# Rotated queries and keys interleaved over the partitions, one copy per half stack, and another order of the exchange's quarters

### Which function is being tuned?

```python
x = L0_attn_x                                  # (2, 1024, 128), float32
xn = _layernorm(x)
# attention: 16 heads of 64, keys and values from a latent of 64
q = einsum('bsd,qd->bsq', xn, wq)              # split into heads
k = einsum('bsl,ql->bsq', xn @ w_kv_down.T, w_k_up)
q = q * cos + _rotate_half(q) * sin            # the same for k
scores = einsum('bhsd,bhtd->bhst', q, k) / sqrt(64) + causal
out = einsum('bhst,bhtd->bhsd', softmax(scores), v)
attn = einsum('bsq,dq->bsd', out, wo)
return x + attn + _ffn(xn)                     # 16 experts, 4 chosen, and a shared one
```

### Which lines change?

The weights `wq` and `w_kup` are handed over with their rows in another order, so that after the projection `roped` holds the two pairs of heads on alternate partitions: partition 64a + 2j + p is row j of head a of pair p. The table of angles follows that order. A half stack is then one copy, from every second partition of `roped` with both rotary halves into all 128 partitions of the stack: partition 64a + 2j + t. Queries and keys have the same order of rows, so their product is the same. The whole first stacks are two copies each. The exchange issues its quarters in the order 0, 2, 1, 3.

```diff
-STACK = 16 * 4
+STACK = 16
         def halves(bank, t):
-            return ps[:, bank, :].rearrange("p (g h t j) -> p t g h j", g=2, h=4, t=2)[:, t]
+            return ps[:, bank, :].rearrange("p (g t m) -> p t g m", g=2, t=2)[:, t]
         def quad_rows(weights, t):
-            return weights.rearrange("p (g t) (h j) -> p t g h j", t=2, h=4)[:, t]
+            return weights.rearrange("p (g t) m -> p t g m", t=2)[:, t]
...
             def stack(n, p):
-                for a in range(2):
-                    for t in range(2):
-                        head, at = 2 * p + a, HD * a + HALF * t
-                        sp.dma_start(qk[p][at:at + HALF, :, :],
-                                     roped[n % 2][HALF * head:HALF * head + HALF, :, t, :]).then_inc(in_first[p], 16)
+                for q in range(2):
+                    sp.dma_start(qk[p][:, q, :], roped[n % 2][bass.ds(p, HD, step=2), q]).then_inc(in_first[p], 16)
...
-                for qi in range(4):
+                for qi in (0, 2, 1, 3):
                     sp.dma_start(fastT[s][:, qi], zig[k % ZIGS][32 * qi:32 * qi + 32]).then_inc(in_fast[s], 16)
...
             def stack_half(n, p, q):
-                for a in range(2):
-                    for t in range(2):
-                        head, at = 2 * p + a, HD * a + HALF * t
-                        sp.dma_start(qk[p][at:at + HALF, q, :],
-                                     roped[n % 2][HALF * head:HALF * head + HALF, q, t, :]).then_inc(in_qk[p], 16)
+                sp.dma_start(qk[p][:, q, :], roped[n % 2][bass.ds(p, HD, step=2), q]).then_inc(in_qk[p], 16)
...
-                        pe.wait_ge(in_first[p], STACK)
+                        pe.wait_ge(in_first[p], 2 * STACK)
...
-    rope = np.ascontiguousarray(np.tile(rope, (4, 1, 1)))
+    rope = np.ascontiguousarray(rope[np.arange(P) // 2 % HALF])
+
+    def by_quad(rows):
+
+        return rows.reshape(QUADS, 2, 2, 2, HALF, -1).transpose(0, 3, 2, 4, 1, 5).reshape(rows.shape)
...
-        "x": L0_attn_x, "wq": L0_attn_wq, "w_down": L0_attn_w_kv_down, "w_kup": L0_attn_w_k_up,
+        "x": L0_attn_x, "wq": by_quad(np.asarray(L0_attn_wq)), "w_down": L0_attn_w_kv_down, "w_kup": by_quad(np.asarray(L0_attn_w_k_up)),
```

More of the change, by code:

```diff
@@ L870, in rotate @@
                         if n == 2:
-                            pool.wait_ge(in_first[p], STACK)
+                            pool.wait_ge(in_first[p], 2 * STACK)
                         else:
```

### What does the profiler show before the change?

One profiled execution on the slowest core, in us unless ns is written; L12 is line 12 of the kernel. 1 busy time (PEld: TensorE's weight loads), 2 busy tenths in 40 slices (PEclk: granted clock), 3 DMA queues, 4 the chain that ended last, 5 costly groups with the idle time before them and its releaser, 6 DMA issues.

```text
span 575.6 us, 12317 instructions
## 1 busy us (share of the span) xinstructions
PE 494.1 (86%) x4395; PEld 347.9 (60%) x4402; DVE 416.3 (72%) x868; ACT 359.5 (62%) x961; POOL 310.9 (54%) x260
## 2 busy tenths in 40 slices
PE   2899999986899698989997989798879899687885
PEld 2757777753466465656675656566657566465664
DVE  5495637348797768777896979597859698677960
ACT  2364232346587657676885868587848687566862
POOL 2003403005687758586885869587939597222333
PEclk9599999998899979899998999899979899989997
DMA  9510003305798989898899988888988888989984
GB/s 275 168 38 2 0 1 63 84 2 108 179 206 198 205 208 216 207 227 216 207 217 208 221 213 216 206 222 219 224 218 209 211 215 206 213 209 206 237 220 121
DMA packets 55038, 101.03 MB, mean 176 GB/s; under 512 B 10544, under 2 KB 17600, under 8 KB 54848
## 3 DMA queue, kind: packets, MB, share of 16 engines
q1 hardware_dynamic: 52416, 98.79, 71.2%
q10 hardware_dynamic: 2560, 1.45, 0.8%
HBM read 6.37 MB, written 1.05 MB: 13 GB/s over the span
## 4 chain that ended last, share of the span: by engine, by line
SPq 42%; PE 28%; DVE 11%; issue 8%; DMA 7%; ACT 2%; POOL 2%; DVEq 0%; POOLq 0%; ACTq 0%
SPq L248 30%; SPq L264 12%; PE ps L417 8%; PE ps L475 5%; DVE prob L794 5%; PE ps L493 5%; DMA qk<-roped 4%; DVE zig L807 4%; DMA fastT<-zig 2%; PE ps L363 2%; PE ps L448 1%; PE ps L333 1%; DMA acc<-x 1%; PE ps L477 1%; PE ps L379 1%
## 5 line engine op out<-in xcount | busy, mean ns | idle before, releaser
L794 DVE CUSTOM_DVE_ANT_0 prob<-ps,mask 128x1024 f32<-128x1024 f32 (+7 forms) x256 | 181.8, 746 | 85.7 <-PE ps L417 84.9
L417 PE MATMUL ps<-qk 64*128 64x512 f32 (+3 forms) x768 | 173.1, 558 | 57.3 <-DMA qk<-roped 37.0
L616 ACT ACTIVATE prob<-prob,negmax 128x1024 f32<-128x1024 f32 (+7 forms) x256 | 198.9, 782 | 13.9 <-DVE negmax L794 13.9
L807 DVE STREAM_TRANSPOSE zig<-prob 128x1152 f32<-128x1152 f32 x128 | 175.7, 1373 | 1.7 <-DMA fastT<-zig 1.7
L883 POOL TENSOR_TENSOR acc<-acc,scaled 128x256 f32<-128x256 f32 x128 | 93.6, 732 | 123.7 <-ACT scaled L519 117.2
L865 POOL TENSOR_TENSOR prod<-raw,rope 128x1024 f32<-128x1024 f32 x53 | 125.7, 2373 | 56.9 <-issue 30.2
L448 PEld LDWEIGHTS ps<-fastT,latp 128*64 128x64 f32 x2304 | 126.1, 138 | 29.4 <-issue 22.2
L448 PE MATMUL ps<-fastT,latp 128*64 128x128 f32 x2304 | 141.5, 277 | 2.4 <-DMA fastT<-zig 2.4
L417 PEld LDWEIGHTS ps<-qk 64*128 64x128 f32 x768 | 68.6, 196 | 121.3 <-issue 80.2
L519 ACT ACTIVATE scaled<-ps,rden 128x128 f32<-128x128 f32 x256 | 73.2, 369 | 94.9 <-PE ps L460 94.9
L874 POOL TENSOR_TENSOR roped<-prod 128x512 f32<-128x512 f32 x64 | 81.5, 1274 | 38.7 <-DVE prod L686 34.6
(11 more groups left out here) (112 smaller groups left out, 293.6 us busy)
## 6 DMA issues: line engine op xcount, KB each, us to landing
fastT<-zig SPq DMA_DIRECT2D x256, 288.0 KB, 5.2
qk<-roped SPq DMA_DIRECT2D x112, 128.0 KB, 3.7
qk<-roped SPq DMA_DIRECT2D x8, 256.0 KB, 5.4
rope<-c_rope SPq DMA_DIRECT2D x1, 1536.0 KB, 12.1
acc<-x SPq DMA_DIRECT2D x2, 512.0 KB, 5.6
wq_raw<-wq ACTq DMA_DIRECT2D x1, 512.0 KB, 6.7
wo_raw<-wo ACTq DMA_DIRECT2D x1, 512.0 KB, 7.8
sel_raw<-c_sel SPq DMA_DIRECT2D x1, 512.0 KB, 7.2
```

Of the source, the lines that this page charges most:

```text
L417: mm = nc.tensor.matmul(to, qk[p][half, 0, rows], qk[p][half, 1, lo:hi], start=True, stop=True)
L616: nc.scalar.activation(row, row, ACT.Exp, bias=negmax[:, col:col + 1], scale=-1.0, accum_out=den[:, col:col + 1]).then_inc(exp_done, 1)
L794: nc.vector.tensor_tensor_reduce(row_sb(k, r), row_ps(k, r), mask[:, S - width:], -1.0, 3e38, ALU.add, ALU.min, accum_out=negmax[:, col:co ...
L807: nc.vector.transpose(zig[k % ZIGS][:, :, a].rearrange("p c b n -> p b c n"), prob[k % 2][a][:].rearrange("p (b c n) -> p b c n", b=QB + 1 ...
```

### How fast was the old version?

| what | value |
|---|---|
| median of three runs | 579.04 us |
| the profiled execution | 577.39 us |
| its span | 575.6 us |
| busy: TensorE, VectorE, ScalarE, GpSimd | 494.1, 416.3, 359.5, 310.9 us |
| TensorE idle before L417 until a copy into `qk` landed | 37.0 us, 13 times |
| exchange: transfers, each, issue to landing | 256, 288 KB, 5.2 us |
| half stacks: copies, each, issue to landing | 112, 128 KB, 3.7 us |
| 16 copy engines busy, 250 to 310 us | 0.89, 216 GB/s |

### What did the forecast say?

The prediction took SyncE's copy queue to bound the attention stage. A unit going from 55.3 to about 50.5 us, 4.8 us less, over seven units makes 34 us: 579 - 34 = 545 us; predicted 546 us, 529 to 568 us in 8 of 10 cases.

### What happened to the run time?

Run time went down by 9.3%.

The kernel takes 526.29 us (median of 4 runs, 524.83 to 527.68) against 582.04 us (4 runs, 577.48 to 586.47) for the kernel before in the same comparison: ratio 0.9066, 95% interval 0.8981 to 0.9151. It is about 55.8 us faster.

A forecast was written before the change was run, and what follows sets the result against it.

The forecast's parts named there:

- What keeps a unit above TensorE's 47.7 us: Attention stage: queue, DVE and each unit's start keep a unit of eight groups above at least 47.7 us, at about 50.5 us.
- The queue bounds the kernel before: Attention stage from about 122 us on: SyncE's copy queue sets the pace, with 42% of the chain and 55.3 us per unit.
- One large copy is cheaper than four small ones: Half stacks in attention: one copy holds SyncE's queue about 2 us in place of 3.8, saving 7 us per unit.
- The rival that the four small copies cost what their bytes cost: Half stacks: one 512 KB copy holds the queue as long as four of 128 KB; 578 us, chance of within 2% 0.15.
- Because, besides the smaller number, its rows spread over more of the memory: Half stacks: each copy reads 64 and writes 128 partitions where it used 32, part of the 3.8 to 2 us claim.
- The order of the quarters gives nothing to 2 us per unit: Exchange transfers in attention: the other order of the quarters saves nothing to 2 us per unit.
- Neighbours that read different halves of the partitions: Exchange: the new order lets neighbouring transfers read different halves of the partitions, put at nothing to 2 us per unit.

### Why was the prediction right on the bottleneck and wrong on the size?

The forecast was 546 us with 529 to 568 us around it; the measured time is 526.29 us, against 582.04 us for the kernel before. The main cause of the outcome is that the kernel before was paced by SyncE's queue of copies and the kernel after is paced by TensorE. The queue's share of the chain that ended last went from 42% to 1%, and a unit of eight groups from 55.0 to 47.5 us in the mean. Two reliefs of the queue did this. Making a half stack (queries or keys of one pair of heads, 512 KB) one copy in place of four, alone, gave 36 us (545.4 us). Letting the exchange's four transfers, each of which reads 32 partitions of `zig`, alternate between the two halves of the partitions, alone, gave 30 us (551.4 us). Together they give 55.8 us.

**What keeps a unit above TensorE's 47.7 us: wrong, and this is the step that failed.** The forecast took 7 us and 0 to 2 us off a unit of 55.3 us, which gives 46.3 to 48.3 us, and rightly named 47.7 us as TensorE's floor. Then it stopped at 50.5 us, on the ground that the queue, VectorE and the start of each unit would hold the kernel above the floor. No row gave a price for that. This term of 2.8 us in each of seven units put the number 20 us off. The runs showed that nothing holds the kernel above the floor: the unit takes 47.7 us where it was read and 47.5 us in the mean, and TensorE is busy for 244.7 of 250 us. The queue has time to spare: between 200 and 450 us it waited 53.2 us for VectorE's next probabilities, where it had waited 3.2 us before. An estimate from the runs with one part each says the same: they took 4.5 and 3.7 us off the mean unit, so with both in the queue would need 55.0 - 4.5 - 3.7 = 46.8 us. The start of a unit was no obstacle either: TensorE's 37.0 us of waiting for stacks before were the queue's doing, and none is left. From the first to the last of the later half stacks the profiled executions differ by 371.16 - 320.74 = 50.4 us, where the forecast had 34 us. TensorE's floor also fits the parts, 36 and 30 us alone, not summing to 66 us: below the floor, queue time that is saved is only waited away.

**The queue bounds the kernel before: right.** Both parts touch only copies, and each alone moved the time by over 5%. The forecast took 10.3 us for eight exchange issues from one of the longer entries; the mean is 9.7 us.

**One large copy is cheaper than four small ones: right, and its size was too large.** The forecast had 7 us per unit. With the one copy alone the mean unit went from 55.0 to 50.5 us, 4.5 us. The copy's own time in the queue fell from 3.9 to 1.0 us, but eight exchange issues grew from 9.7 to 10.9 us. The time of one issue is not a fixed price: in the kernel before, issues of the same 288 KB took between 0.54 and 2.6 us. What one issue doesn't wait, the next may. The rival that the four small copies cost what their bytes cost, and that nothing is gained, is refuted by the same run.

**Because, besides the smaller number, its rows spread over more of the memory: wrong.** Four copies of the same size as before, but spread over all partitions, took 581.13 us, as long as the kernel before (ratio 0.9975), although their packets kept the 16 copy engines busy for 392 us in place of 410 us. One, two and four copies per half stack took 545.4, 554.7 and 581.1 us with the same bytes and row length, about 0.3 to 0.6 us for each further copy. The one thing that the trace shows each copy to add is 16 packets: 88 copies fewer are 1408 packets fewer. Whether the price arises there, where the copy is issued, or from the fewer rows in each copy was not tried.

**The order of the quarters gives nothing to 2 us per unit: too small.** Alone it took the mean unit from 55.0 to 51.3 us, 3.7 us, and the kernel down by 30 us. This miss and the one on the copies nearly cancel: the forecast took 7 to 9 us off the queue, the runs with one part each 8.2 us. That this sum fits is luck.

**Neighbours that read different halves of the partitions: right as far as shown.** Two of the quarters lie in partitions 0 to 63, two in 64 to 127. The orders that alternate between the halves, 0, 2, 1, 3 and 0, 3, 1, 2, took 551.4 and 547.7 us; the order 0, 1, 3, 2, which changes neighbours but still reads two quarters of one half in a row, took 583.68 us, no better than 0, 1, 2, 3. Several transfers are under way at once (issue to landing 5.2 us at 1.2 us per issue), so neighbours can get in each other's way; that they do so where they read is argued from the orders and not seen in a trace. The Trainium skill, page "SBUF — State Buffer", section "Door 1: The DMA port swizzle", says that partitions 0 to 31 and 0 to 63 reach the same 8 of 16 ports and 64 to 127 the other 8. The four orders agree with that. The same page's section "Can I just issue two DMAs to hit both halves?" states that two such transfers serialize, measured at only 6% over a single one. Here the alternation took the time for which the packets kept the copy engines busy from 410 to 376 us, 8%, and the kernel that waited for it down by 5.8%, so for this stream of reads from 32 partitions the measurement decides.

**The clock, which the forecast left out.** TensorE's busy time fell from 494.1 to 480.3 us for the same matmuls. Stretches of the kernel before, around the stall ahead of a pair's first scores, then of the kernel after (us, busy of TensorE, its weight loads, VectorE, ScalarE and GpSimd, then granted clock, copy engines' share, GB/s):

```profile
304.00:307.00 3.00, 2.89 (x40) 1.95 (x36) 3.00 (x8) 2.47 (x8) 2.76 (x4) 1.00 0.96 217
307.00:310.20 3.20, 0.03 (x2) 0.07 (x2) 1.05 (x2) 1.72 (x5) 2.30 (x2) 0.91 0.87 195
310.20:313.00 2.80, 2.80 (x8) 1.35 (x10) 0.00 (x0) 0.00 (x0) 0.00 (x0) 0.50 0.91 165
313.00:317.00 4.00, 3.81 (x52) 3.13 (x50) 3.41 (x5) 2.88 (x8) 1.51 (x3) 0.99 0.90 235
```

```profile
200.00:450.00 250.00, 244.70 (x2544) 173.26 (x2542) 229.05 (x468) 210.73 (x592) 215.00 (x169) 1.00 0.88 247
```

The eight matmuls of the scores behind two stalls of the kernel before (start us, us, ..., the wait before them):

```profile
310.17 3.40 PE L417 MATMUL ps<-qk 64*128 64x512 f32 x8 [3.28 <-DMA qk<-roped]
...
338.20 1.99 PE L417 MATMUL ps<-qk 64*128 64x512 f32 x8 [2.56 <-DMA qk<-roped]
```

TensorE stood still for 3.28 us, waiting for a stack, and came back at a granted clock of 0.50, its 1.2 GHz level. The eight matmuls of the next scores then took 3.40 us; after a stall of 2.56 us later, at 338.20 us, eight of the same form took 1.99 us at 1.00. Without the stalls the clock stays at 1.00 (2.4 GHz) through the 250 us shown of the kernel after. The wait was thus dearer than its own length, by 1.4 us where the clock fell. How much of the 55.8 us comes back this way was not measured apart.

### What carries over to other kernels?

When the chain of waits runs through a queue of copies for two fifths of the span and the next engine's own pace can be read between its waits, take that pace as the landing point of the forecast once the savings reach it, and leave time above it only for a wait that is shown to have another cause. In a queue that sets the pace count copies as well as bytes: going from four copies to one took 36 us off the kernel and 8 us off the time of the packets when the spread was the same, and the same bytes in four well-spread copies helped not at all. Where transfers that follow one another read narrow bands of partitions, let them alternate between partitions 0 to 63 and 64 to 127; it costs one line to try.

### What was not expected of the hardware?

The order of four otherwise equal transfers was worth 5.8% of the kernel: 551.4 us and 547.7 us with the halves alternating, 583.7 us with 0, 1, 3, 2. Spreading four 128 KB copies over the partitions took 18 us off the packets' time (410 to 392 us) and nothing off the kernel, and each copy beyond the first of a half stack cost about 0.3 to 0.6 us with the same bytes in all.
